# The same steps in another sequence on all five engines of a two-layer cross-attention kernel

**Profiler page.** How to read it: one execution, slowest core, us unless ns; L and a number is a source line. 1 busy time by engine, 2 the same in 40 slices (tenths; PEclk the granted TensorE clock), 3 DMA queues, 4 the chain that set the end, 5 groups by cost and what they waited for, 6 DMA issues and landing times. The chain is left out here.

```text
span 461.9 us, 10884 instructions
## 1 busy us (share of the span) xinstructions
PE 409.3 (89%) x3844; PEld 327.4 (71%) x3844; DVE 355.3 (77%) x810; ACT 245.9 (53%) x707; POOL 128.6 (28%) x246
## 2 busy tenths in 40 slices
PE   3797889998798999899999989989999899799992
PEld 2666667785577778678677867967868688687871
DVE  6889899876885898799699699779967465145785
ACT  4334578775364555555574554564554344365662
POOL 5255124032322140232213123043011300346242
PEclk9999999999999999999999999999999999989997
DMA  7913445754302220103111221021400200222022
GB/s 216 338 36 104 141 150 187 251 193 143 115 25 62 77 78 27 35 13 101 39 47 58 59 70 47 13 81 29 156 13 13 65 28 2 68 70 70 23 81 91
DMA packets 27603, 39.44 MB, mean 85 GB/s; under 512 B 4001, under 2 KB 21665, under 8 KB 27553
## 3 DMA queue, kind: packets, MB, share of 16 engines
q1 hardware_dynamic: 24416, 28.24, 19.2%
q0 software_dynamic: 3136, 10.52, 7.4%
HBM read 25.12 MB, written 13.63 MB: 84 GB/s over the span
## 5 line engine op out<-in xcount | busy, mean ns | idle before, releaser
L1164 DVE TENSOR_REDUCE mx<-xyz 128x8 f32<-128x512 f32 x64 | 43.7, 683 | 7.5 <-PE xyz L1521 7.4
L1166 DVE TENSOR_TENSOR E<-xyz,mx 128x512 f32<-128x512 f32 x64 | 44.3, 692 | 2.2
L1550 PE MATMUL xyz<-cst,E 128*128 128x128 f32 x256 | 36.7, 279 | 9.4 <-ACT E L837 7.2
L873 ACT ACTIVATE th<-b_ps,mrh 128x256 f32<-128x256 f32 (+1 forms) x45 | 20.1, 449 | 38.6 <-PE b_ps L1680 35.5
L1550 PEld LDWEIGHTS xyz<-cst,E 128*128 128x128 f32 x256 | 28.3, 140 | 17.5 <-ACT E L837 12.0
L1677 PE MATMUL b_ps<-w_gu_hi,ms_hi 128*128 (+2 forms) x90 | 36.4, 405 | 2.1 <-DVE hid L1250 1.6
L1521 PE MATMUL xyz<-kT,qT 32*64 32x128 f32 (+1 forms) x768 | 34.8, 319 | 1.1
L1564 PEld LDWEIGHTS xyz<-vb,kT 128*64 128x64 f32 x1024 | 31.6, 138 | 4.9 <-issue 4.4
L1564 PE MATMUL xyz<-vb,kT 128*64 128x18 f32 (+1 forms) x1024 | 33.2, 218 | 1.3 <-DVE kT L1174 0.4
L261 POOL TENSOR_TENSOR qk<-E 128x256 f32<-128x256 f32 x16 | 14.3, 891 | 70.6 <-DVE E L1146 70.5
L1677 PE MATMUL b_ps<-w_gu_lo,ms_hi 128*128 (+2 forms) x90 | 33.3, 371 | 0.0
(11 more groups left out here) (347 smaller groups left out, 1188.5 us busy)
## 6 DMA issues: line engine op xcount, KB each, us to landing
qkv_rows<-qrow SPq DMA_DIRECT2D x13, 384.0 KB, 2.8
xm<-h_rows SPq DMA_DIRECT2D x17, 128.0 KB, 2.1
h_rows<-xm SPq DMA_DIRECT2D x17, 128.0 KB, 2.0
x_sb<-in_x_dram SPq DMA_DIRECT2D x8, 256.0 KB, 3.1
out_dram<-over_gu_lo SPq DMA_DIRECT2D x16, 128.0 KB, 1.8
xq<-x_rows SPq DMA_DIRECT2D x13, 128.0 KB, 2.5
over_gu_hi<-in_x_dram SPq DMA_DIRECT2D x3, 512.0 KB, 8.1
ctxT_a<-in_ctxT_dram SPq DMA_DIRECT2D x8, 128.0 KB, 3.2
```

The lines of the kernel that those rows point to most:

```text
L873: act.activation(th[i % 2][:, 0:w], m_banks(m)[j % 2][:, 0:w], ACT.Tanh, scale=mrh[:, m % 2:m % 2 + 1]).then_inc(S["th_ready"], 1)
L1164: dve.tensor_reduce(mx[:, t, heads], s, AX.X, ALU.max).then_inc(max_ready, 1)
L1166: dve.tensor_tensor(E[t][:, b * 512:(b + 1) * 512].rearrange("p (h k) -> p h k", k=SEQ), s, mx[:, t, heads].unsqueeze(2).to_broadcast([P, ...
L1550: last = pe.transpose(xy[t][:, a // 4, (a % 4) * P:(a % 4 + 1) * P], E[t][:, a * P:(a + 1) * P], ident)
```

**Timings so far.**

| | before |
|---|---|
| median of 3 runs | 465.54 us |
| time of the profiled execution | 464.0 us |
| its span | 461.9 us |
| TensorE matmul (PE) busy | 409.3 us (89%) |
| VectorE (DVE) busy | 355.3 us (77%) |
| ScalarE (ACT) busy | 245.9 us (53%) |
| GpSimd (POOL) busy | 128.6 us (28%) |
| mean granted TensorE clock | 0.986 |

**Reference program.**

```python
vm = expert_mask(token_type_ids)[..., None]          # 32 x 64 tokens, H = 256, 16 heads
x = rms_norm(hidden, ln_in_w)
mixed = where(vm, x @ v_qkv, x @ l_qkv)              # 256 x 768 each
q, k = apply_rotary(q, k, position_ids, l)
ctx = sdpa(q, k, v, causal=True)
hidden = hidden + where(vm, ctx @ v_dense, ctx @ l_dense)
cq = rms_norm(hidden, ln_post_cross_w) @ cq_w
ck, cv = split(encoder_outputs @ ckv_w)
hidden = hidden + sdpa(cq, ck, cv, causal=False) @ cdense_w
mi = rms_norm(hidden, ln_post_attn_w)                # experts: 256 -> 688 -> 256
hidden = hidden + where(vm, (silu(mi @ v_gate) * (mi @ v_up)) @ v_down,
                            (silu(mi @ l_gate) * (mi @ l_up)) @ l_down)
# layer 1
mem = memory @ W_mem.T                               # 64 keys of each sequence
c = softmax(hidden @ mem.T / 16) @ mem
gate = sigmoid(concat(hidden, c) @ W_gate.T + b_gate)
out = rms_norm(hidden + gate * c) * norm_w
```

**Change tried.** Only the lists in `ORDER` differ; each engine still does every step, and no step has another body. In W0 the loads, the position steps (`pos`), the rank table and `table` move, and the load of the layer 1 weights (`load_wb`) moves there from W1. From W1 on, steps of the two tiles of a pair, of the expert chain and of the next pair stand in turn where two or more of a kind stood together. The late splits of weights (`wsplit:11` to `wsplit:19`) move, `miT` of the next expert tile and `qkT` of the next pair move ahead, and `load_cb` goes from W7 to W3. The expert tiles of MID keep nearly the same sequence. L1 is re-sorted on ScalarE, VectorE and TensorE.

```diff
 ("W0", dict(
     sp="""
-        load_types:0 load_rk:0 load_id:0 q_in:0 load_ln:0 load_w:0 load_w:1 q_in:1 load_w:2 load_w:3
-        load_xs:1 q_in:2 load_zero:0 load_xs:2 load_xs:3 load_cst:0 load_w:4 load_ca:0 load_w:5 q_in:3 load_wa:0 load_w:7 load_w:6
-        q_in:4 q_in:5 q_in:6 load_w:9 load_x:0""",
+        load_types:0 load_ln:0 q_in:0 load_rk:0 q_in:1 load_w:0 load_id:0 load_wa:0 load_w:1 load_w:2
+        load_w:3 load_zero:0 load_xs:1 load_w:4 q_in:2 load_w:5 load_w:7 q_in:3 load_ca:0 load_wb:0
+        load_cst:0 load_xs:2 load_xs:3 q_in:4 load_w:6 q_in:5 q_in:6 q_in:7""",
     dve="""
-        route_t:0 rank:0 q_T:0 wsplit:0 wsplit:1 rank2:0 wsplit:2 wsplit:3 rank3:0 q_out:0 q_T:1 pos:0 masks:0
-        q_out:1 table:0 rope:0 q_T:2 q_out:2 q_out:3 rope:1 qkT:0 qkT:1 q_out:4 score:0 score:1 q_out:5 probT:0
...
+        route_t:0 pos:0 rank:0 wsplit:0 q_T:0 rank2:0 table:0 wsplit:1 wsplit:2 wsplit:3 q_out:0 q_T:1
+        rank3:0 q_out:1 q_out:2 rope:0 q_T:2 q_out:3 rope:1 masks:0 qkT:0 qkT:1 q_out:4 score:0 score:1
...
     pe="""
-        rank:0 q_T:0 q_T:1 q_v:0 q_qk:0 q_v:1 q_T:2 q_qk:1 q_qk:2 table:0 q_v:2 q_v:3 q_qk:3 q_qk:4 q_v:4
-        qkT:0 qkT:1 score_a:0 score_a:1 score:0 score:1 q_v:5 q_qk:5 probT:0 probT:1 q_T:3 pv:0 q_qk:6 pv:1
...
+        rank:0 q_T:0 q_T:1 table:0 q_v:0 q_qk:0 q_qk:1 q_v:1 q_v:2 q_qk:2 q_T:2 q_qk:3 q_v:3 q_qk:4 q_v:4
+        qkT:0 qkT:1 score_a:0 score:0 score_a:1 q_v:5 score:1 q_qk:5 probT:0 probT:1 q_T:3 pv:0 q_v:6 pv:1
...
 ("W2", dict(
     pe="""
-        miT:0 cdense:3 qkT:4 qkT:5 score_a:4 score:4 score_a:5 score:5 gu0:0 gu1:0 probT:4 probT:5 gu2:0 pv:4
-        pv:5 hT0:0 hT1:0 ctxT:4 ctxT:5 down:0 dense:4 dense:5 h1T:4 h1T:5 miT:1 cproj:4 cproj:5 cscore_a:4
-        cscore_a:5 cscore:4 cscore:5 gu0:1 gu1:1 gu2:1 cprobT:4 cprobT:5 hT0:1 hT1:1 cpv:4 cpv:5 down:1
-        cctxT:4 cctxT:5 qkT:6 cdense:4 cdense:5""",
+        cdense:2 qkT:4 cdense:3 qkT:5 score_a:4 score:4 score_a:5 score:5 gu0:0 probT:4 gu1:0 probT:5
+        gu2:0 hT0:0 pv:4 pv:5 ctxT:4 hT1:0 ctxT:5 dense:4 dense:5 h1T:4 down:0 cproj:4 h1T:5 miT:1
+        cscore_a:4 cscore:4 cproj:5 gu0:1 cscore_a:5 cscore:5 gu1:1 cprobT:4 gu2:1 cprobT:5 hT0:1 cpv:4
+        cpv:5 hT1:1 down:1 cctxT:4 qkT:6 cctxT:5 cdense:4 miT:2""",
 ("W2", dict(
     sp="""
-        q_in:15 load_w:17 load_w:16 load_w:18 q_in:16 load_w:19 q_st:17 q_st:18 load_x:4 q_st:19 q_st:20 m_in:0""",
+        q_st:17 load_w:17 load_w:16 q_st:18 load_w:18 load_w:19 q_st:19 q_st:20 m_in:0 m_in:1""",
 ("L1", dict(
     pe="""
...
-        attnT:12 mscore:14 mctx:10 attnT:13 mscore:15 gate:9 attnT:14 mctx:11 attnT:15 mctx:12 mctx:13 gate:10
-        mctx:14 mctx:15 gate:11 gate:12 gate:13 gate:14 gate:15""",
+        h3T:15 mctx:9 gate:8 hw:15 mctx:10 attnT:11 gate:9 mctx:11 attnT:12 mscore:15 attnT:13 gate:10
+        attnT:14 attnT:15 gate:11 mctx:12 mctx:13 mctx:14 mctx:15 gate:12 gate:13 gate:14 gate:15""",
```

More of the change, by code:

```diff
@@ new lines, in xattn_kernel @@
+                    wsplit:4 rope:0 qkT:0 qkT:1 q_out:4 score:0 wsplit:5 probT:0 score:1 probT:1 q_T:3 rope:1 q_out:6
+                    ctxT:0 q_sq:4 q_T:4 ctxT:1 q_out:8 q_T:5 q_sq:5 wsplit:6 q_sq:6 h1T:0 h1T:1 dense:0 dense:1
+                    cproj:0 cproj:1 q_T:6 q_sq:7 q_sq:8 cscore:0 q_out:9 wsplit:7 q_T:7 q_sq:9 cscore:1 q_out:10
+                    cprobT:0 wsplit:8 cprobT:1 q_out:11 q_T:8 rope:2 cctxT:0 wsplit:9 cctxT:1""",
+                dve="""
+                    route_t:0 pos:0 rank:0 wsplit:0 q_T:0 rank2:0 table:0 wsplit:1 wsplit:2 wsplit:3 q_out:0 q_T:1
+                    rank3:0 q_out:1 q_out:2 rope:0 q_T:2 q_out:3 rope:1 masks:0 qkT:0 qkT:1 q_out:4 score:0 score:1
+                    q_out:5 probT:0 probT:1 q_T:3 rank4:0 pv:0 wsplit:4 q_out:6 ctxT:0 pv:1 q_out:7 wsplit:5 q_T:4
+                    ctxT:1 q_out:8 rank5:0 q_T:5 dense:0 dense:1 q_out:9 rank6:0 q_T:6 cscore:0 q_out:10 cscore:1
+                    cprobT:0 q_T:7 rope:2 rope:3 q_out:11 cprobT:1 cpv:0 q_T:8 wsplit:6 cpv:1 q_out:12 wsplit:7
+                    cdense:0 qkT:2 q_T:9""",
@@ L407, in xattn_kernel @@
-                    cprobT:1 cpv:0 q_qk:11 q_T:8 cpv:1 cctxT:0 q_v:12 qkT:2 cctxT:1 cdense:0""",
+                    rank:0 q_T:0 q_T:1 table:0 q_v:0 q_qk:0 q_qk:1 q_v:1 q_v:2 q_qk:2 q_T:2 q_qk:3 q_v:3 q_qk:4 q_v:4
+                    qkT:0 qkT:1 score_a:0 score:0 score_a:1 q_v:5 score:1 q_qk:5 probT:0 probT:1 q_T:3 pv:0 q_v:6 pv:1
+                    q_qk:6 ctxT:0 q_qk:7 q_v:7 q_T:4 ctxT:1 q_v:8 q_qk:8 q_T:5 dense:0 dense:1 q_v:9 h1T:0 h1T:1
+                    cproj:0 cproj:1 q_T:6 cscore_a:0 cscore_a:1 cscore:0 cscore:1 q_v:10 q_qk:9 cprobT:0 q_T:7 q_qk:10
@@ L408, in xattn_kernel @@
+                    cprobT:1 q_v:11 q_qk:11 cpv:0 q_T:8 cpv:1 cctxT:0 q_v:12 qkT:2 cctxT:1 cdense:0""",
             )),
@@ L415, in xattn_kernel @@
[L415 to L418, removed]
+                    rope:3 q_T:9 qkT:2 qkT:3 wsplit:10 q_out:12 q_sq:10 q_T:10 q_out:13 q_sq:11 q_sq:12 q_sq:13 q_T:11
@@ L419, in xattn_kernel @@
+                    score:2 q_out:14 probT:2 score:3 probT:3 q_T:12 q_out:15 wsplit:11 wsplit:12 wsplit:13 ctxT:2
+                    q_T:13 q_out:16 q_sq:14 ctxT:3 q_T:14 q_out:17 dense:2 h1T:2 wsplit:14 wsplit:15 cproj:2 q_T:15
+                    q_sq:15 q_sq:16 q_out:18 wsplit:16 q_T:16 wsplit:17 q_out:19 h1T:3 q_out:20 cproj:3 dense:3
+                    cscore:2 wsplit:18 fold:0 cscore:3 cprobT:2 wsplit:19 cprobT:3 cctxT:2""",
                 dve="""
-                    q_T:9 qkT:2 qkT:3 q_out:13 wsplit:10 wsplit:9 q_T:10 score:2 q_out:14 wsplit:11 q_T:11 score:3
@@ L427, in xattn_kernel @@
+                    dense:2 q_sq:16 dense:3 get:4 get:5""",
                 pe="""
[L428 to L431, removed]
@@ L432, in xattn_kernel @@
-                    cctxT:2 cctxT:3 cdense:2""",
+                    q_T:9 qkT:3 cdense:1 q_qk:12 q_v:13 score_a:2 q_T:10 q_qk:13 score:2 score_a:3 q_v:14 q_qk:14
+                    q_T:11 score:3 probT:2 q_v:15 q_qk:15 probT:3 q_T:12 pv:2 pv:3 ctxT:2 q_v:16 q_qk:16 q_T:13
+                    dense:2 ctxT:3 q_v:17 h1T:2 q_qk:17 q_T:14 dense:3 q_v:18 cproj:2 q_T:15 q_qk:18 q_v:19 cscore_a:2
+                    cscore:2 q_T:16 q_qk:19 q_v:20 h1T:3 q_qk:20 cproj:3 cscore_a:3 cscore:3 fold:0 cprobT:2 cprobT:3
@@ L440, in xattn_kernel @@
-                    hT1:0 ctxT:4 ctxT:5 m_sq:1 h1T:4 h1T:5 miT:1 cproj:4 cproj:5 dense:4 dense:5 gu0:1 cscore:4 gu1:1
-                    gu2:1 cscore:5 cprobT:4 cprobT:5 hT0:1 hT1:1 cctxT:4""",
+                    cctxT:3 m_sq:0 qkT:4 rope:4 miT:0 qkT:5 rope:5 score:4 probT:4 gu0:0 score:5 gu1:0 gu2:0 probT:5
+                    m_sq:1 hT0:0 ctxT:4 ctxT:5 hT1:0 h1T:4 cproj:4 miT:1 h1T:5 cproj:5 dense:4 gu0:1 cscore:4 dense:5
+                    gu1:1 cscore:5 gu2:1 cprobT:4 cprobT:5 hT0:1 m_sq:2 hT1:1""",
@@ L442, in xattn_kernel @@
                 dve="""
-                    rope:4 rope:5 cdense:2 qkT:4 qkT:5 cdense:3 miT:0 score:4 score:5 gu0:0 probT:4 probT:5 gu1:0 gu2:0
-                    pv:4 pv:5 hT0:0 hT1:0 ctxT:4 ctxT:5 dense:4 dense:5 miT:1 down:0 cscore:4 gu0:1 cscore:5 gu1:1 gu2:1
-                    cprobT:4 cprobT:5 hT0:1 hT1:1 rope:6 cpv:4 cpv:5 rope:7 cdense:4 cdense:5""",
+                    rope:4 rope:5 cdense:2 qkT:4 qkT:5 cdense:3 miT:0 score:4 score:5 gu0:0 gu1:0 probT:4 probT:5
+                    gu2:0 pv:4 pv:5 ctxT:4 hT0:0 ctxT:5 dense:4 dense:5 hT1:0 miT:1 down:0 cscore:4 gu0:1 cscore:5
@@ L455, in xattn_kernel @@
                 sp="""
[L456 removed]
+                    load_x:4 load_cb:0 m_in:2 m_out:0 load_x:6 load_ca:6 m_in:3""",
                 act="""
[L458 to L460 removed]
+                    cctxT:4 qkT:6 cctxT:5 miT:2 qkT:7 gu0:2 rope:6 rope:7 score:6 gu1:2 score:7 probT:6 gu2:2 probT:7
@@ L461, in xattn_kernel @@
+                    m_sq:3 hT0:2 hT1:2 miT:3 ctxT:6 ctxT:7 h1T:6 gu0:3 cproj:6 dense:6 h1T:7 cproj:7 dense:7 cscore:6
+                    gu1:3 cscore:7 gu2:3 cprobT:6 cprobT:7 hT0:3 hT1:3 cctxT:6 cctxT:7""",
                 dve="""
-                    qkT:6 qkT:7 miT:2 down:1 score:6 gu0:2 score:7 gu1:2 gu2:2 probT:6 probT:7 hT0:2 hT1:2 pv:6 pv:7
-                    ctxT:6 ctxT:7 miT:3 down:2 dense:6 dense:7 gu0:3 cscore:6 cscore:7 gu1:3 gu2:3 cprobT:6 cprobT:7 hT0:3
-                    hT1:3 rope:8 cpv:6 cpv:7 rope:9 cdense:6 cdense:7""",
+                    miT:2 down:1 cdense:5 qkT:7 score:6 gu0:2 score:7 probT:6 gu1:2 gu2:2 probT:7 pv:6 hT0:2 hT1:2
@@ L465, in xattn_kernel @@
+                    pv:7 miT:3 ctxT:6 ctxT:7 down:2 dense:6 dense:7 gu0:3 cscore:6 cscore:7 gu1:3 cprobT:6 gu2:3
+                    cprobT:7 hT0:3 rope:8 hT1:3 cpv:6 cpv:7 rope:9 cdense:6 qkT:8""",
                 pool="""
-                    rope:6 rope:7 m_sq:2 sort:4 get:8 get:9 m_sq:3 dense:6 dense:7""",
+                    rope:6 rope:7 m_sq:2 sort:4 m_sq:3 get:8 get:9 dense:6 dense:7""",
                 pe="""
```

(103 more changed lines are left out.)

99 lines of the change are left out of this document (44 added, 55 removed).

**Effect.** Run time went down by 1.5%.

The changed kernel takes 457.92 us (456.12 to 459.48, 4 runs) against 465.51 us (464.41 to 465.74): a ratio of 0.9846, 95% interval 0.9811 to 0.9882. Timed once more beside the kernel before on another occasion it was 457.82 against 463.81 us, a ratio of 0.9868 (0.9805 to 0.9931). So it is 6 to 7.6 us faster.

What follows compares the result with a forecast made beforehand. TensorE was taken to bound the kernel. From 465.5 us, 6 us came off (5 of the named waits, 1 of small waits), 2 were added for the head and 1 for interleaving: 462.5 us, 8 times in 10 between 455 and 469.

Steps and rivals of the forecast that it cites:

- the two waits that it named as the gain: Middle: TensorE waits for ScalarE's exponential (cross probabilities, 7.2 us in 14 waits) and for VectorE (h1's turn, 3.4 us in 5).
- Only TensorE's standing time can change: Whole kernel: the change moves steps and removes none, so only TensorE's idle time can shrink or grow.
- About half of 10.6 us of waits come back: Middle: about half of TensorE's waits for the exponential and h1 is regained, 5 us.
- An expert product (gu) between the turns of the two tiles' cross probabilities covers the exponential.: Middle: a gu step between cprobT of the two tiles gives TensorE work during its 7.2 us of waits.
- The turn of h1 ahead of the expert's down product covers VectorE.: Middle: h1T:4 ahead of down gives TensorE work during its 3.4 us of waits for VectorE.
- 1 us lost to finer interleaving: Outside the head: finer interleaving makes VectorE late elsewhere, costing 1 us.
- 2 us lost in the head: Head: net charge of 2 us, with small weight loads and position steps now standing earlier.
- The loads of small weights ahead of the second weight piece: Head: four small weight loads now precede the second qkv weight piece; part of the 2 us net charge.
- the later load of the rank constants: Head: should cost little, since the route table started at 4.92 us, behind the types' own conversion.
- The strongest way to the slower side: Head: 1 MB of layer 1 weights delays scatter and qkv tiles 5 us, middle's gain halves: near 469 us.
- The tail, nearly the same.: After 450 us: TensorE has hardly any work, 3.03 us of 11.90, and the last tiles' order stays nearly the same.

**Why the time fell, and where the prediction was right or wrong.**

**The main cause.** TensorE's lists for the six pair stages W2 to W7, with those of the engines that feed it, now put work where it used to stand. Those stages take 225.5 us instead of 231.5. With the pair stages alone in the new sequence and everything else old (but for the seam) they took 226.4 us and the kernel 459.51 us against 463.81 beside it, ratio 0.9897 (0.9832 to 0.9962). With the pair stages alone put back they took 231.7 us and the kernel 463.18 us against 464.90, ratio 0.9994 (0.9971 to 1.0017). The changed kernel, timed again beside the first of these, took 457.82 us. So the pair stages carry 4.3 of 6.0 us where they stood alone, and without them no gain can be measured. Not all of the 6.0 us in the pair stages is of the sequence: 2.9 us are in the first of them, which before held a stretch at half of TensorE's clock. The other five ran at full clock and took 191.1 us before, 188.0 after, and 187.8 to 187.9 in the three other executions with the new lists.

**The forecast was 462.5 us, 455 to 469, faster; 457.92 us were measured.** The side was right, and so were the two waits that it named as the gain: TensorE's turn of the cross probabilities behind ScalarE's exponential, and its turn of h1 (the rows after the first attention) behind VectorE. For the first of them the step that was to remove it was the wrong one, and several terms were mis-sized, in part against each other: the waits and the head came out better than forecast, the losses worse.

- *Only TensorE's standing time can change, as no step is added or removed.* It did not hold: TensorE's busy time grew by 4.3 us. The strip products of the scores, the same 768 with a mean of 320 ns against 319, are busy 41.1 us instead of 34.8. Each tile's strips come in two steps of eight, the second waiting for the first. With both tiles in hand the gap was filled; with one tile the second step's weight loads waited 0.54 us for the first, and 16 strips took 1.41 us, where the 32 of both tiles took 1.84 us.
- *About half of 10.6 us of waits come back, 5 us.* That was too little. Of 7.2 us for the exponential and 3.4 us for h1 over the whole run 1.8 and 0.3 us are left, 8.5 us gone.
- *An expert product (gu) between the turns of the two tiles' cross probabilities covers the exponential.* That is not what covered it. With the turns and gu products put back in their old sequence the wait for the exponential stayed at 0.5 us in the six pairs. With the stretch from the dense product to the cross scores put back, and the gu product still between the turns, it was 6.7 us, more than the 5.3 of the kernel before, and the kernel took 464.76 us. In stage W3, whose new list has no gu product between those turns, the wait fell from 1.4 us to 0.2 at most. What removed it was the first tile's cross scores ahead of the second tile's projection, which the forecast had not: with projections and cross scores put back on TensorE alone the wait was 8.7 us. The gu product has its worth elsewhere: without it between the turns TensorE stood 3.9 us for VectorE's copies of the turned probabilities, and the kernel took 463.3 us.
- *The turn of h1 ahead of the expert's down product covers VectorE.* This fits: with the stretch from the dense product to the cross scores put back 3.0 us of that wait returned in the six pairs; with only the projection and cross scores put back it did not.
- *1 us lost to finer interleaving that makes VectorE late elsewhere.* In the six pairs there are two new waits, 1.6 us for VectorE's low part of the turned context and 1.1 us for ScalarE's copy of the projected queries.
- *2 us lost in the head.* The wrong side: the head ended at 74.4 us instead of 76.3. The loads of small weights ahead of the second weight piece did cost: ScalarE waited 1.74 us for that piece, and TensorE 2.2 us for the low part of the weights, 1.3 before. But the later load of the rank constants cost nothing, as the route table started at 4.79 us, before at 4.92, and the wait of 2.7 us for ScalarE's first qkv output is gone. It hardly counts in the end: the next period gave 1.5 us back, and with the new head alone the kernel took 464.53 us, ratio 0.9988 (0.9955 to 1.002).
- *The strongest way to the slower side, layer 1's weights loaded ahead of the late rows,* did not come: in the first 50 us DMA was busy 0.61 of the time instead of 0.54, and TensorE 36.51 us instead of 34.09.
- *The tail, nearly the same.* So it was: from the last pair to the end 104.1 us instead of 105.0.

**The parts don't add.** Undone one at a time, the turns (463.3 us, ratio 0.9982) and the dense stretch (464.76 us, 1.0019) each took back about all of the gain, and putting only the projection and cross scores of TensorE back, with the other engines' lists left new, cost more than that (468.48 us, 1.0103). All of the pair stages put back came to 463.18 us (0.9994). A step moved on one engine has its profit only where the others deliver in that sequence. And where there was little left to move, nothing was gained: in W4 the old list already ran the first tile's cross scores ahead of the second's, its projections and turns stay as they were, and its pair went from 37.9 to 38.8 us.

**What stays open.** The 1.7 us between the kernel with the pair stages alone (459.51) and the changed one (457.82) is within the spread of the runs and is not assigned. What the gap between a tile's two steps of strips costs in the time of the kernel was not isolated, nor how much of pair 2's 2.9 us is of the sequence and how much of the clock.

**What to carry to other kernels.**

Where every engine has a fixed list, read the busiest engine's waits by what released them, and look one step further back: the exponential came late because the scores ahead of it were done for both tiles together. Serve one chain's long latency path (scores, maximum, exponential) first and spread independent products over the gaps, and re-sort all engines that take part at once; half of such a change can be as slow as none, or slower. When part of a schedule is spliced into another, check the period around the seam before judging the part by its total.
